# Node rows' mean squares in attention layers 1 and 2: from TensorE columns to a ScalarE square and a VectorE sum

## The edit

In attention layers 1 and 2 the node groups' squares are taken by ScalarE from the loaded rows, before the bias is added, and VectorE sums them over the features. The loaded row h and the bias c give (h + c)^2 = h^2 + 2hc + c^2: the sum of 2hc comes as a fourth extra column of the table (column D + 3 of `wx`, made once), the mean of c^2 with epsilon as the root's bias. The mean-square matmuls of these groups go; sum groups and layer 3 keep theirs. The plan's time for a node tick, by which the pieces of the weights are placed, goes from 2.6 to 2.0.

```diff
@@ -43,7 +43,7 @@
 XR = 10
 BATCHES = ((0, 32), (32, 64), (64, ROWP))
 LAST_BATCHES = ((0, ROWP),)
-PLAN = BATCHES, (96, 190, 290), 2.6, 2.6
+PLAN = BATCHES, (96, 190, 290), 2.0, 2.6
 LAST_PLAN = LAST_BATCHES, (280,), 3.4, 5.0
 
 
@@ -62,7 +62,7 @@
         i = a.pop(0) if a and (a[0] < open_to or open_to == AG) else None
         plan.append((n.pop(0) if n else None, i, w))
         at += node_time * (plan[-1][0] is not None) + sum_time * (i is not None)
-        if not n and i is None:
+        if not n and i is None and pieces:
             at = max(at, ready[pieces[0][0]])
         if w is not None and w[1] == (8 if w[0] else 7):
             open_to = 2 * batches[w[0]][1] // G4
@@ -206,7 +206,7 @@
         self.bet = sb("bet", [128, D]); self.wgam = sb("wgam", [D, D]); self.mean_col = sb("mean_col", [D, 1])
         self.cxt = sb("cxt", [D, 3]); self.ca = sb("ca", [128, 3])
         self.goes = sb("goes", [ROWP, 256]); self.pre = sb("pre", [ROWP, 256]); self.flag_goes = sb("flag_goes", [1, ROWP])
-        self.eps = sb("eps", [128, 1])
+        eps = sb("eps", [128, 4]); self.eps, self.shift2 = eps[:, 0:1], eps[:, 1:4]
 
         self.t2 = dram("t_h1", SLOTS + NPAD, H)
         self.t3 = dram("t_x1", SLOTS + NPAD, D)
...
@@ -388,6 +389,17 @@
             nc.vector.tensor_tensor(self.wx[:, :, 0:D], self.wx[:, :, 0:D], over(0), ALU.subtract).then_inc(kept, 1)
             nc.vector.tensor_tensor(self.cx[:, :, 0:D], self.cx[:, :, 0:D], over(1), ALU.subtract).then_inc(centred, 1)
             nc.vector.tensor_scalar(self.bet[:], self.bet[:], mean[:, 2, 0:1], None, ALU.subtract).then_inc(kept, 1)
+            dve.wait_ge(centred, 1)
+            dve.wait_ge(kept, 18)
+            nc.vector.scalar_tensor_tensor(out=prod[:, 0], in0=self.wx[:, :, 0:D], scalar=2.0, in1=self.cx[:, :, 0:D],
+                                           op0=ALU.mult, op1=ALU.mult).then_inc(crossed, 1)
+            nc.vector.scalar_tensor_tensor(out=prod[:, 1], in0=self.cx[:, :, 0:D], scalar=1.0 / D, in1=self.cx[:, :, 0:D],
+                                           op0=ALU.mult, op1=ALU.mult).then_inc(crossed, 1)
+            dve.wait_ge(crossed, 2)
+            nc.vector.tensor_reduce(self.wx[:, :, D + 3], prod[:, 0], AXX, ALU.add).then_inc(crossed, 1)
+            nc.vector.tensor_reduce(self.shift2[:], prod[:, 1], AXX, ALU.add).then_inc(crossed, 1)
+            dve.wait_ge(crossed, 4)
+            nc.vector.tensor_scalar(self.shift2[:], self.shift2[:], EPS, None, ALU.add).then_inc(crossed, 1)
             dve.wait_ge(columns, 1)
             nc.vector.tensor_copy(self.cxt[:], p_x[:, 0:3 * D].rearrange("p (l f) -> p l f", l=3)[:, :, 0]).then_inc(kept, 1)
 
@@ -1986,24 +1998,32 @@
                 dve_x, dve_y, act_qy, dve_ss, act_sd2, dve_inv2, act_res, dve_res = (
                     sem(n) for n in ("dve_x", "dve_y", "act_qy", "dve_ss", "act_sd2", "dve_inv2", "act_res", "dve_res"))
             else:
-                nhn = sb("nhn", [128, 3, G4, XW]); ahn = sb("ahn", [128, 3, G4, XW])
+                nss = sb("nss", [128, 2, G4]); nhn = sb("nhn", [128, 3, G4, XW]); ahn = sb("ahn", [128, 3, G4, XW])
             pe_nt, act_nt, act_nq, pe_nq, pe_nh, dve_ninv, dve_nhn = (
                 sem(n) for n in ("pe_nt", "act_nt", "act_nq", "pe_nq", "pe_nh", "dve_ninv", "dve_nhn"))
             act_aw, dve_aw, pe_at, dve_as, act_at, act_aq, pe_aq, pe_ah, dve_ainv, dve_ahn, act_att = (
                 sem(n) for n in ("act_aw", "dve_aw", "pe_at", "dve_as", "act_at", "act_aq", "pe_aq", "pe_ah", "dve_ainv", "dve_ahn", "act_att"))
-            act_sd = sem("act_sd")
+            act_nsd, act_asd, dve_ns, dve_nss = (sem(n) for n in ("act_nsd", "act_asd", "dve_ns", "dve_nss"))
+            rows_of = lambda t: t.rearrange("p (c f) -> p c f", c=G4)
             pe_k, dve_k, act_k, v = sem("pe_k"), sem("dve_k"), sem("act_k"), sem("v")
             m_out, gap_in, gap_out, fac_in, fac_pe, f_done, carried = (
                 sem(n) for n in ("m_out", "gap_in", "gap_out", "fac_in", "fac_pe", "f_done", "carried"))
             idp = self.ident[0:ROWP, 0:ROWP]
             halves = lambda x: x.rearrange("q (p j) -> q j p", j=2)
             msg = lambda c: self.msgs[:, c, 0:D]
-            roots = {}
+            asked = {}
             for n, a, w in plan:
                 if n is not None and 0 <= n - 2 < DG:
-                    roots["n", n - 2] = len(roots) + 1
+                    asked["n", n - 2] = (max((g for k, g in asked if k == "n"), default=-1) + 1, max((g for k, g in asked if k == "a"), default=-1) + 1)
                 if a is not None and 0 <= a - 3 < AG:
-                    roots["a", a - 3] = len(roots) + 1
+                    asked["a", a - 3] = (max((g for k, g in asked if k == "n"), default=-1) + 1, max((g for k, g in asked if k == "a"), default=-1) + 1)
+
+            def roots_taken(pe, kind, g):
+
+                nodes_asked, sums_asked = asked[kind, g]
+                if last_layer:
+                    wait(pe, act_nsd, nodes_asked)
+                wait(pe, act_asd, sums_asked)
             made = []
             for n, a, w in plan:
                 made.append([])
@@ -2045,6 +2065,8 @@
                 def nodes(i):
                     if i < DG:
                         wait(sp, pe_nt, i - UN + 1)
+                        if not last_layer:
+                            wait(sp, dve_nss, i - UN + 1)
                         sp.dma_start(nh[:, i % UN], self.nodes(self.th[layer], 0, i)).then_inc(narr[i % UN], 16)
                     if 0 <= i - 4 < DG and not last_layer:
                         g = i - 4
@@ -2119,15 +2141,16 @@
                     if 0 <= i - 1 < DG:
                         g = i - 1
                         pe.wait_ge(narr[g % UN], 16 * (g // UN + 1))
-                        wait(pe, act_nq, g)
+                        wait(pe, act_nq if last_layer else act_nt, g)
                         for j in range(G4):
                             t = nc.tensor.transpose(p_nt[:, j * D:(j + 1) * D], nh[:, g % UN, j, 0:D], self.ident[:])
                         t.then_inc(pe_nt, 1)
                     if 0 <= i - 2 < DG:
                         g = i - 2
-                        pe.wait_ge(act_nq, g + 1)
-                        wait(pe, act_sd, roots["n", g] - 1)
-                        self.mean_squares(p_q, nsq[:, g % 2]).then_inc(pe_nq, 1)
+                        if last_layer:
+                            pe.wait_ge(act_nq, g + 1)
+                            roots_taken(pe, "n", g)
+                            self.mean_squares(p_q, nsq[:, g % 2]).then_inc(pe_nq, 1)
                         pe.wait_ge(act_nt, g + 1)
                         if last_layer:
                             wait(pe, dve_y, place["n", g - 2] + 1 if g >= 2 else 0)
@@ -2150,7 +2173,7 @@
                     if 0 <= i - 3 < AG:
                         g = i - 3
                         pe.wait_ge(act_aq, g + 1)
-                        wait(pe, act_sd, roots["a", g] - 1)
+                        roots_taken(pe, "a", g)
                         self.mean_squares(p_q, asq[:, g % 2]).then_inc(pe_aq, 1)
                         pe.wait_ge(act_at, g + 1)
                         if last_layer:
@@ -2242,12 +2265,23 @@
                         act.wait_ge(pe_nt, g + 1)
                         wait(act, pe_nh, g - 1)
                         nc.scalar.activation(nnt[:, g % 2], p_nt[:], ACT.Identity, bias=bias).then_inc(act_nt, 1)
-                        nc.scalar.activation(nsq[:, g % 2], p_nt[:], ACT.Square, bias=bias).then_inc(act_nq, 1)
+                        if last_layer:
+                            nc.scalar.activation(nsq[:, g % 2], p_nt[:], ACT.Square, bias=bias).then_inc(act_nq, 1)
                     if 0 <= i - 2 < DG:
                         g = i - 2
-                        act.wait_ge(pe_nq, g + 1)
                         wait(act, dve_ninv, g - 1)
-                        nc.scalar.activation(nsd[:, g % 2], p_q[:, 0:G4], ACT.Sqrt, bias=self.eps[:]).then_inc(act_sd, 1)
+                        if last_layer:
+                            act.wait_ge(pe_nq, g + 1)
+                            nc.scalar.activation(nsd[:, g % 2], p_q[:, 0:G4], ACT.Sqrt, bias=self.eps[:]).then_inc(act_nsd, 1)
+                        else:
+                            act.wait_ge(dve_nss, g + 1)
+                            nc.scalar.activation(nsd[:, g % 2], nss[:, g % 2], ACT.Sqrt, bias=self.shift2[:, layer:layer + 1],
+                                                 scale=1.0 / D).then_inc(act_nsd, 1)
+                    if 0 <= i - 1 < DG and not last_layer:
+                        g = i - 1
+                        act.wait_ge(narr[g % UN], 16 * (g // UN + 1))
+                        wait(act, dve_ns, g - 1)
+                        nc.scalar.activation(rows_of(nsq[:, g % 2]), nh[:, g % UN, :, 0:D], ACT.Square).then_inc(act_nq, 1)
 
                 def sums(i):
                     if i < AG:
@@ -2267,7 +2301,7 @@
```

(14 more changed lines are left out.)

## What the kernel has to compute

```python
def layer(h_in, p):
    Wl, asl, adl, Wel, ael, bl, gl, bel = p
    h = h_in @ Wl
    a = (h @ asl)[src_f] + (h @ adl)[dst_f] + ea_f @ (Wel @ ael)
    a = jnp.where(a > 0, a, 0.2 * a)
    m = jax.ops.segment_max(a, dst_f, num_segments=n)
    ea = jnp.exp(a - m[dst_f])
    denom = jax.ops.segment_sum(ea, dst_f, num_segments=n)
    alpha = ea / denom[dst_f]
    out = jax.ops.segment_sum(h[src_f] * alpha[:, None], dst_f, num_segments=n) + bl
    mu = jnp.mean(out, axis=-1, keepdims=True)
    var = jnp.var(out, axis=-1, keepdims=True)
    out = (out - mu) * jax.lax.rsqrt(var + 1e-05) * gl + bel
    return (out, None)
h, _ = jax.lax.scan(layer, x, (W, att_src, att_dst, W_e, att_edge, bias, ln_gamma, ln_beta))
```

## Where the time went without the edit

| | before |
|---|---|
| time, median of 3 (lowest, highest) | 3575.92 us (3560.05, 3576.02) |
| profiled execution: time, span | 3583.1 us, 3581.3 us |
| TensorE busy, share of the span | 2993.3 us, 84% |
| VectorE busy | 2681.8 us, 75% |
| ScalarE busy | 2364.0 us, 66% |
| GpSimd busy | 2134.9 us, 60% |
| mean granted TensorE clock | 0.848 |

### Its profile

The page is one execution under the profiler, slowest core; times in us unless marked ns, Lnnn a source line. Parts: engine busy times, 40 slices in busy tenths (PEclk is TensorE's granted clock), DMA queues, the critical chain, the costliest instruction groups (busy, mean ns, idle before and its releaser), DMA issues. The chain is left out here.

```text
span 3581.3 us, 70121 instructions
## 1 busy us (share of the span) xinstructions
PE 2993.3 (84%) x18625; PEld 2466.1 (69%) x18625; DVE 2681.8 (75%) x8976; ACT 2364.0 (66%) x6177; POOL 2134.9 (60%) x2195
## 2 busy tenths in 40 slices
PE   5997899968887997888466699997999978988893
PEld 3776677755554654544366599997999868888883
DVE  5997899985443885999577448676487778889994
ACT  3997899952221555788466567666587657777994
POOL 7777777737775774775477477303772047720677
PEclk9999999979896998999688799879988777776555
DMA  4778775545563564565478589756897568875552
GB/s 124 222 219 133 152 172 183 171 138 164 162 173 94 146 154 125 146 181 174 145 227 236 176 270 285 217 189 195 269 283 239 180 195 276 263 235 176 163 165 83
DMA packets 429483, 671.96 MB, mean 188 GB/s; under 512 B 80739, under 2 KB 167414, under 8 KB 429196
## 3 DMA queue, kind: packets, MB, share of 16 engines
q1 hardware_dynamic: 354764, 558.83, 50.2%
q0 software_dynamic: 69408, 107.46, 12.8%
q10 hardware_dynamic: 5024, 2.30, 0.3%
HBM read 376.96 MB, written 295.31 MB: 188 GB/s over the span
## 5 line engine op out<-in xcount | busy, mean ns | idle before, releaser
L662 POOL DMA_INDIRECT msgs<-t_gat,row_i x591 | 568.1, 961 | 596.3 <-POOLq L158 412.6
L2244 ACT ACTIVATE t_nnt<-t_p_nt,cxt 128x512 f32<-128x512 f32 x294 | 201.2, 684 | 324.9 <-PE t_p_nt L2124 322.2
L1769 PEld LDWEIGHTS t_p_q<-mean_col,t_nsq 128*128 128x128 f32 x2352 | 362.4, 235 | 7.7 <-issue 7.7
L1769 PE MATMUL t_p_q<-mean_col,t_nsq 128*128 128x1 f32 x2352 | 347.0, 269 | 5.5 <-ACT t_asd L2270 3.9
L2038 POOL DMA_INDIRECT out_rows<-t_x,own_i x197 | 202.4, 1027 | 217.4 <-ACT t_x L2294 162.2
L2124 PE MATMUL t_p_nt<-ident,t_nh 128*128 128x128 f32 x1176 | 227.1, 327 | 74.1 <-DMA t_nh<-t_gat 63.2
L1762 PE MATMUL t_p_nh<-wx,t_nnt 128*128 128x132 f32 x1568 | 264.7, 320 | 1.4 <-DVE t_nhn L1783 1.1
L679 POOL DMA_INDIRECT dg_g_ring<-in_x,dst_i x197 | 192.5, 977 | 117.7 <-DVE g_xb L1237 60.7
L654 POOL DMA_INDIRECT gc_ring<-t_x,row_i x197 | 191.8, 973 | 117.0 <-issue 59.1
L654 POOL DMA_INDIRECT rg_ring<-t_x,row_i x197 | 197.4, 1002 | 106.8 <-issue 51.9
L654 POOL DMA_INDIRECT g_ring<-t_h,row_i x197 | 193.1, 980 | 87.5 <-issue 58.9
(11 more groups left out here) (407 smaller groups left out, 8672.3 us busy)
## 6 DMA issues: line engine op xcount, KB each, us to landing
t_nh<-t_gat SPq DMA_DIRECT2D x294, 264.0 KB
t_gat<-t_nhn SPq DMA_DIRECT2D x196, 264.0 KB
t_x<-de_x SPq DMA_DIRECT2D x196, 256.0 KB
t_ah<-t_gat SPq DMA_DIRECT2D x150, 264.0 KB
t_x<-t_x SPq DMA_DIRECT2D x148, 256.0 KB, 3.9
t_gat<-t_ahn SPq DMA_DIRECT2D x100, 264.0 KB
t_gat<-de_h SPq DMA_DIRECT2D x98, 264.0 KB
de_x<-in_x SPq DMA_DIRECT2D x97, 256.0 KB
```

The lines of the kernel that those rows point to most:

```text
L662: self.nc.gpsimd.indirect_dma_start(out=self.msgs[:, c, 0:width], out_offset=None, in_=table, in_offset=bass.IndirectOffsetOnAxis(ap=idx[: ...
L1769: last = self.nc.tensor.matmul(p_q[:, j:j + 1], sq[:, j * D:(j + 1) * D], self.mean_col[:], start=True, stop=True)
L2244: nc.scalar.activation(nnt[:, g % 2], p_nt[:], ACT.Identity, bias=bias).then_inc(act_nt, 1)
```

## Forecast, written ahead of the run

No single engine bounds: TensorE is full in node-only ticks, while VectorE's added sum sets mixed ticks. Per layer 16 + 20 - 25 plus a few, about +15 over two layers, gives 3605 us, between 3530 and 3660.

## On the chip

Slower: a run takes 0.96% more time than it did.

| | before | after |
|---|---|---|
| time, median (lowest, highest), 10 runs each | 3565.18 us (3549.72, 3576.02) | 3602.28 us (3587.45, 3605.23) |
| profiled execution: time, span | 3583.1, 3581.3 us | 3600.6, 3598.8 us |
| layers 1 and 2, from layer 1's first message gather to layer 3's | 868.8 us | 888.2 us |

The changed kernel is slower: ratio 1.0096, 95% interval 1.0074 to 1.0117, 37 us. The profiled execution of before lies 18 us above its median, so this pair of traces is only 17.5 us apart, with the two changed layers 19.4 us longer.

The account below looks back on a forecast made before the run.

Parts of the forecast that it names:

- What bounds the mixed ticks: Node group plus sum group: VectorE's 4.0 plus 0.8 makes 4.9 us instead of 4.4, 16 us a layer lost.
- Node-only ticks: Attention layer 1's node-only stretch: 2.2 us now, afterwards a 2.3 us loop with waits, nothing won at full clock.
- TensorE's relief pays at half clock: Roughly 125 us a layer near half clock, such as the first rows, shrink by a fifth, 25 us.
- The bill of the lone weight pieces: Last batch's weights: nodes run out first under the new plan, nine pieces stand alone, about 20 us a layer.
- The sum's whole price: VectorE's sum and added column, 0.8 us a node group: some 0.5 us on each of 32 mixed ticks, 16 us a layer.
- the sum 16 + 20 - 25 and a few: Per layer: mixed ticks, lone pieces, less half-clock relief, plus a few for idle TensorE's clock at the sum-only end; about +15.

## Review

### Why the prediction was right, and which of its terms were not

The kernel became 37 us slower, 3602.28 against 3565.18 us, and the main cause is VectorE's added work in the node groups of attention layers 1 and 2, where it lengthens the mixed ticks (steps of the plan that do a node group and a sum group). With the sum cut to 16 of 128 features, the added value taken from the squares and all else in place, the loss was gone: ratio to before 0.9947 instead of 1.0096, 53 us less. With the same new plan in both, mixed ticks are 4.49 us on mean in the trace of the kernel before and 5.07 in the changed kernel's, some 18 us a layer, and the other kinds of tick stay within 2 us a layer each. The forecast was 3605 us, 29 us over the 3575.92 us that it took for before.

**What bounds the mixed ticks: right.** The forecast read VectorE's 9.0 of 10 us as an engine without room and put the mixed tick at 4.9 us instead of 4.4. Its working, 4.0 plus 0.8, makes 4.8; the 4.9 has 0.1 for gaps that it does not name. Measured: 4.92, of which VectorE is busy 4.61 (9.38 of 10). The sum takes 0.677 us (forecast 0.67) and the added column 0.17. That it is engine time and not the chain behind it is shown: with the sum moved a tick earlier, mixed ticks stayed at 4.92 us, and with 0.47 us less of sum they became 0.48 us shorter. The Trainium skill, "VectorE: DVE Perf Modes", section "Rules for kernel authors", advises to consider restructuring a `tensor_reduce` on a hot path; this trace agrees, with 0.677 us added to a tick that had 0.4 us of VectorE time left. On the same page of the Trainium skill, the cycle table of the section "The TRN2 errata" would give 0.59 us for 512 elements, as an estimate from its 58 fixed cycles, and the section says itself that this row under-predicts; the trace's two sizes, 208 ns for 64 elements and 677 for 512, make it 1.05 ns an element and some 140 ns fixed.

**Node-only ticks: right in kind.** The forecast said that sum, column, root, reciprocal and products follow one another in 2.3 us and that TensorE's relief would win nothing there at full clock. Measured: 2.30 us against 2.19, so a little is lost. With the sum a tick earlier the tick fell to about 2.0 us.

**TensorE's relief pays at half clock: right, and near its size.** The forecast gave 25 us a layer. With the eight matmul records kept beside the sum the kernel took 1.5%, 52 us over the two layers, more than the changed kernel (37 in the traces), while at full clock its ticks were about the same length (2.27 and 4.97 us). By the traces half of the relief falls in node groups that have a weight piece beside them: nine of these took 42.0 us with the squares kept and 34.3 without. TensorE was full at half clock for 105 us of the two layers with the squares kept and for 10 in the changed kernel. With the squares in place this time varies: 170 us in the trace of before, 75 in the kernel before with the new plan.

**The bill of the lone weight pieces: the step that failed.** The forecast charged 20 us a layer because the new plan leaves the nine pieces that make the third batch's softmax weights with no node groups beside them. They do stand alone, for some 21 us. But with the old plan put back the changed kernel gained only about 10 us in all (ratio 1.0067 instead of 1.0096, intervals overlapping; 16 us in the traces), and the new plan alone in the kernel before cost nothing measurable (1.0014, 0.9986 to 1.0043). The step counted the lone time as new and left out what the same pieces cost beside node groups. In the kernel before, seven node groups with such a piece took 34.0 us, where seven without take some 16; in the changed kernel with the old plan they took 31.3. So the new plan spends 21 us a layer on lone pieces and gets 15 to 18 back from node groups that are rid of them. How much of their length was the piece's own and how much the lower clock there (0.59 and 0.78) no run separates.

**The sum's whole price: too small.** The forecast charged 16 us a layer, for mixed ticks alone. Between the kernel before with the new plan (1.0014) and the one with both the sum and TensorE's squares (1.0243) stand 2.3%, 81 us by the ratios and 73 by the medians, 36 to 40 a layer; the round of waits that comes with the sum is in it. Tick by tick, from the end of one group's products on VectorE to the end of the next group's, the two traces give 34 a layer: 19 in the 32 mixed ticks, 0.6 us each, 9 in the 20 node ticks with a weight piece beside them, 5 in the 45 plain ones and 1 in the sum-only ones. So the mixed ticks were sized about right, and the rest fell where VectorE had been counted as free.

So the sum 16 + 20 - 25 and a few, +15 a layer, met the measured +18 (half of 37 us) because one term was too small by about 20 and another too large by 15 or more: the bound of the mixed tick was read rightly, and that the total came so near is partly luck. By the runs it reads: sum +73 to 81, plan +5 to 10, relief -52 us for both layers; the traces give 68 for the sum and -37 for the relief. The intervals are 3 to 7 thousandths wide to each side, 10 to 24 us, so these are sizes and not exact shares.

### What to carry to other kernels

Before work is moved from a full engine to one that looks free, read the free one in every stage: VectorE was at 4 of 10 us in one stretch and at 9 in the next, and the second set the price. A TensorE at 10 of 10 is worth relieving where its clock is halved; at full clock the next engine may stand only a tenth behind it. And work that will stand alone costs what it takes there less what it cost beside other work: read the second number, too, from the trace of before.

### What the runs showed of the hardware that was not expected

In layer 1's mixed stretch the granted clock was 1.00 before, with TensorE at 10.00 of 10 us; in the changed kernel it was 0.84 in most 10 us stretches of one trace, with TensorE at 8.84, and 1.00 in the same stretches of the other, with TensorE at 7.40. The tick was 4.92 us in both: the records per 10 us, 66 and 65, did not follow the clock, since VectorE stood at 9.38 in both. A mean granted clock of the two layers that rises from 0.86 to 0.88 went with a longer time. ScalarE's square of 512 elements took 614 ns from the loaded rows in place of 680 ns from the transposed ones.
